# Turns of crowded count blocks in different eighths of the dense units, and another order of the head

**Trace summary.** One profiled execution on the slowest core, in us unless ns is written; L12 is line 12 of the kernel. 1 busy time (PEld: TensorE's weight loads), 2 busy tenths in 40 slices (PEclk: granted clock), 3 DMA queues, 4 the chain that ended last, 5 costly groups with the idle time before them and its releaser, 6 DMA issues.

```text
span 1666.4 us, 22455 instructions
## 1 busy us (share of the span) xinstructions
PE 1620.6 (97%) x7767; PEld 1356.8 (81%) x7767; DVE 906.5 (54%) x1698; ACT 469.6 (28%) x830; POOL 108.7 (7%) x192
## 2 busy tenths in 40 slices
PE   7999779999999999999999999999999999999997
PEld 5787457788888888889798998998989888888884
DVE  7666777736411421555343443443433688888868
ACT  3334554412111200112231231321312222222348
POOL 3111134400000000001000000000001000000000
PEclk9999799999999999999999999999999999999998
DMA  7413113457633454556420220211213233333321
GB/s 264 168 61 130 53 71 120 145 208 266 234 133 101 169 184 161 195 183 197 185 102 26 76 76 29 97 51 50 101 34 142 101 113 113 113 113 113 113 90 48
DMA packets 55920, 205.38 MB, mean 123 GB/s; under 512 B 5330, under 2 KB 13852, under 8 KB 50340
## 3 DMA queue, kind: packets, MB, share of 16 engines
q1 hardware_dynamic: 53524, 191.76, 32.6%
q0 software_dynamic: 2320, 12.58, 1.9%
HBM read 153.85 MB, written 50.47 MB: 123 GB/s over the span
## 4 chain that ended last, share of the span: by engine, by line
PE 93%; DVE 3%; issue 2%; ACT 1%; DMA 1%; DVEq 0%; SPq 0%; ACTq 0%
PE bank L1535 26%; PE bank L1405 25%; PE bank L1516 25%; PE bank L1465 11%; PE bank L1351 3%; PE bank L1378 1%; DVE key_hot L999 1%; DVE w L1059 0%; PE bank L1567 0%; DMA fc_raw<-w_fc 0%; ACT spikes L879 0%; DVE xt L1047 0%; DVE src_hot L997 0%; DVE stats L1014 0%; DMA pr_raw<-w_proj 0%
## 5 line engine op out<-in xcount | busy, mean ns | idle before, releaser
L1405 PE MATMUL bank<-w,xt 128*128 128x512 f32 x1920 | 454.4, 395 | 2.9 <-DVE w L1059 2.6
L1516 PE MATMUL bank<-x2t,fc_w 128*128 128x384 f32 (+1 forms) x2304 | 440.2, 351 | 3.9 <-ACT relu L844 3.9
L1516 PEld LDWEIGHTS bank<-x2t,fc_w 128*128 128x128 f32 x2304 | 413.2, 189 | 29.4 <-DVE fc_w L1193 3.7
L1405 PEld LDWEIGHTS bank<-w,xt 128*128 128x128 f32 x1920 | 359.5, 190 | 78.1 <-issue 3.0
L1535 PE MATMUL bank<-pr_w,hid 128*128 128x512 f32 (+1 forms) x1824 | 418.7, 390 | 0.0
L1535 PEld LDWEIGHTS bank<-pr_w,hid 128*128 128x128 f32 (+1 forms) x1824 | 338.1, 185 | 75.6
L1268 DVE TENSOR_TENSOR y<-y,bank 128x512 f32<-128x512 f32 (+1 forms) x152 | 104.3, 687 | 215.2 <-PE bank L1535 215.2
L1465 PE MATMUL bank<-z,at 128*128 128x512 f32 x800 | 187.0, 392 | 0.0
L1465 PEld LDWEIGHTS bank<-z,at 128*128 128x128 f32 x800 | 148.8, 188 | 30.2
L839 ACT ACTIVATE pr_w<-pr_raw 128x1024 fp32r<-128x1024 f32 x64 | 67.1, 1049 | 363.2 <-PE bank L1535 360.1
L1211 DVE TENSOR_TENSOR square<-relu 128x384 f32<-128x384 f32 (+1 forms) x96 | 56.9, 592 | 142.3 <-ACT relu L844 142.3
(11 more groups left out here) (128 smaller groups left out, 921.4 us busy)
## 6 DMA issues: line engine op xcount, KB each, us to landing
fc_raw<-w_fc SPq DMA_DIRECT2D x64, 512.0 KB, 4.4
pr_raw<-w_proj SPq DMA_DIRECT2D x64, 512.0 KB, 3.5
xt<-xt_dram SPq DMA_DIRECT2D x24, 1024.0 KB, 4.9
xt_dram<-xt SPq DMA_DIRECT2D x18, 1024.0 KB, 4.4
at<-at_dram SPq DMA_DIRECT2D x20, 640.0 KB, 5.3
part_dram<-rows SPq DMA_DIRECT2D x20, 512.0 KB, 3.7
rows<-part_dram SPq DMA_DIRECT2D x20, 512.0 KB, 4.5
rows<-x SPq DMA_DIRECT2D x18, 512.0 KB, 4.9
```

Of the source, the lines that this page charges most:

```text
L1405: ins = nc.tensor.matmul(bank[:, 2 * (u % 2) + q, :], xt[j][:, a, k, :], w[:, k, b, q * HALF:(q + 1) * HALF], start=(k == 0 and m == 0), s ...
L1516: ins = nc.tensor.matmul(bank[:, 4 + (c if g == 0 else j % 2), 0:n], fc_w[:, j % 2, k, a, :], x2t[g][:, k, v, c0:c0 + n], start=(k == 0 an ...
```

**Starting point.**

| What | Value |
|---|---|
| Time, median of 3 runs | 1668.78 us (1667.88 to 1669.49) |
| The profiled execution, its time and span | 1668.4 us, 1666.4 us |
| Busy share of TensorE, VectorE, ScalarE, GpSimd | 97%, 54%, 28%, 7% |
| First dense product, by the chain that ended last | at 13.58 us |
| VectorE in the head, on that chain | extents of the edges 3.42 to 5.30 us, layer norm of tile 0 to 9 us, windows of the chunks 8.78 to 11.02 us |
| Products of count blocks | first at 39.0 us, last at 330.6 us, 474 in all |

**Task.**

```python
def _sage_layer(h, edge_src, edge_dst, deg_inv, W_self, W_neigh, b):
    msg = h[edge_src]
    agg = jax.ops.segment_sum(msg, edge_dst, num_segments=h.shape[0])
    mean = agg * deg_inv[:, None]
    return h @ W_self + mean @ W_neigh + b

h = jax.nn.relu(_sage_layer(layernorm(x), src, dst, deg_inv, W_self0, W_neigh0, b0))
x = x + _sage_layer(h, src, dst, deg_inv, W_self1, W_neigh1, b1)
h = jnp.square(jax.nn.relu(layernorm(x) @ W_fc.T))
y = h @ W_proj.T
# five spiking steps on y: mem = 0.9 mem + y - reset; out = x + mean of the spikes
```

**Change tried.** Each block is cut into steps. The windows 0 to 8 get a fixed number of extra turns (8, 3, 2, 1, 1, 1, 1, 1, 1), each a step of its own with one turn; the last step of a block is a loop that takes what is left, possibly nothing. The 59 steps stand in different eighths of the units 3 to 9 of A0 and 0 to 8 of S0: up to two in a unit of A0, six in units 1 to 4 of S0, five in units 5 to 8, where before a unit of S0 held up to four blocks. The pad behind the edges grows from 8 to 56 chunks, so that a fixed turn may read past the end.

In the head, VectorE subtracts all eight low parts of the first weights (GpSimd did two of them); the edges' extents, window bounds and key columns move from before and within unit 0 to units 1 to 3; rows and weights are loaded ahead of the edges. One store near the start of the feed-forward part moves two loads back.

```diff
-PAD_CHUNKS = 8
+PAD_CHUNKS = 56
-A0_STORES = (5, 9)
+A0_STORES = (5, 7, 9)
...
-for _unit, _ks in [(A0 + 1, (6,))] + [(A0 + n, (3,)) for n in range(2, TILES)] + [(S0 + p, (0, 2, 4, 6)) for p in range(1, 8)] + [(S0 + 8, (0, 2, 4))]:
...
+EXTRA_TURNS = {0: 8, 1: 3, 2: 2, 3: 1, 4: 1, 5: 1, 6: 1, 7: 1, 8: 1}
...
+TURNS = [(i, j) for i in range(WINDOWS) for j in range(extra_turns(i) + 1)]
+STEP_SLOTS, _count = {}, 0
+for _unit, _ks in ([(A0 + 3, (5,))] + [(A0 + n, (3, 6)) for n in range(4, TILES - 1)] + [(A0 + 9, (2,)), (S0, (5, 6, 7))]
+                   + [(S0 + p, (0, 1, 2, 4, 5, 6)) for p in range(1, 5)] + [(S0 + p, (0, 2, 3, 5, 6)) for p in range(5, 9)]):
+    STEP_SLOTS[_unit] = list(zip(_ks, TURNS[_count:]))
+    _count += len(STEP_SLOTS[_unit])
...
+        def turns_of_step(engine, registers, stop, i, j):
+
+            if i % 2 == 0 and j == 0:
+                load_ranges(engine, registers, window_of(i))
+            first, end = registers[2 * (i % 2):2 * (i % 2) + 2]
+            if j > 0:
+                engine.reg_add(first, first, LOOP_CHUNKS)
+            if j < extra_turns(i):
+                engine.reg_add(stop, first, 1)
+                end = stop
...
-            sp.dma_start(dst_int[:, :, :], dst_rows.rearrange("g (h e) -> g h e", h=GROUP)).then_inc(rows_in, 16)
             load_x(0)
-            load_w(0, 0)
+            for k in range(3):
+                load_w(0, k)
+            load_x(1)
+            for k in range(3, KD):
+                load_w(0, k)
+            sp.dma_start(dst_int[:, :, :], dst_rows.rearrange("g (h e) -> g h e", h=GROUP)).then_inc(rows_in, 16)
             for i, columns in enumerate((src_cols, dst_cols)):
...
-            for k in POOL_LOW:
-                pool.wait_ge(w_high, k + 1)
-                nc.gpsimd.tensor_tensor(w[:, k, LO, :], raw_w(k), w[:, k, HI, :].bitcast(F32),
-                                        ALU.subtract).then_inc(w_low_pool, 1)
...
-            extent_of_chunks()
             norm_x(0)
-            chunks_of_windows()
             low_of_row(0, 0)
-            for k in range(2):
-                low_of_w(0, k)
-            bounds_of_windows()
-            for k in range(2, POOL_LOW[0]):
+            for k in range(4):
                 low_of_w(0, k)
             norm_x(1)
-            low_of_w(0, KD - 1)
+            for k in range(4, KD):
+                low_of_w(0, k)
             low_of_row(0, 1)
-            keys_and_ranges()
-            groups_of_targets()
             norm_x(2)
...
+                if n == 1:
+                    extent_of_chunks()
+                    chunks_of_windows()
+                elif n == 2:
+                    keys_and_ranges()
+                    groups_of_targets()
+                elif n == 3:
+                    most_groups()
...
-            def block_of_edges(i):
-                if i % 2 == 0:
-                    ranges[0] = load_ranges(pe, registers, window_of(i))
-                first, end = ranges[0][i % 2]
-                if i >= 2:
-                    pe.wait_ge(counts_copied, i - 1)
-                products_of_set(i, HEAD_SET, i + 1, start=True)
+            def step_of_edges(i, j):
+                first, end = turns_of_step(pe, registers, stop, i, j)
+                if j == 0:
+                    if i >= 2:
+                        pe.wait_ge(counts_copied, i - 1)
+                    products_of_set(i, HEAD_SET, i + 1, start=True)
                 with pe.Fori(first, end, LOOP_CHUNKS) as g:
                     for s in LOOP_SETS:
                         products_of_set(i, s, visit)
                     pe.reg_add(visit, visit, 1)
                     pe.reg_add(next_visit, next_visit, 1)
-                nc.tensor.matmul(bank[:, 4 + i % 2, 0:2], zero_w[:, :], iota[0:P, 0:2], start=False,
-                                 stop=True).then_inc(counts_summed, 1)
+                if j == extra_turns(i):
+                    nc.tensor.matmul(bank[:, 4 + i % 2, 0:2], zero_w[:, :], iota[0:P, 0:2], start=False,
+                                     stop=True).then_inc(counts_summed, 1)
...
             for p in range(TILES):
-                dense(S0, p, {k: (lambda i=i: block_of_edges(i)) for k, i in BLOCK_SLOTS.get(S0 + p, [])})
+                dense(S0, p, {k: (lambda step=step: step_of_edges(*step)) for k, step in STEP_SLOTS.get(S0 + p, [])})
```

More of the change, by code:

```diff
@@ L67 @@
 PHASE = {A0: 0, S0: 1, A1: 2, S1: 3}
-BLOCK_SLOTS = {}
-for _unit, _ks in [(A0 + 1, (6,))] + [(A0 + n, (3,)) for n in range(2, TILES)] + [(S0 + p, (0, 2, 4, 6)) for p in range(1, 8)] + [(S0 + 8, (0, 2, 4))]:
-    for _k in _ks:
-        BLOCK_SLOTS.setdefault(_unit, []).append((_k, sum(map(len, BLOCK_SLOTS.values()))))
-assert sum(map(len, BLOCK_SLOTS.values())) == WINDOWS
+EXTRA_TURNS = {0: 8, 1: 3, 2: 2, 3: 1, 4: 1, 5: 1, 6: 1, 7: 1, 8: 1}
 def window_of(i):
@@ L84, in tile_of, with extra_turns, steps_of @@
     return window_of(i) // PER_TILE
-def blocks_of(unit):
-    return [i for _, i in BLOCK_SLOTS.get(unit, [])]
+def extra_turns(i):
+    return EXTRA_TURNS.get(window_of(i), 0)
+TURNS = [(i, j) for i in range(WINDOWS) for j in range(extra_turns(i) + 1)]
[4 more added lines that the diff above has]
+    _count += len(STEP_SLOTS[_unit])
+assert _count == len(TURNS)
+def steps_of(unit):
+    return [step for _, step in STEP_SLOTS.get(unit, [])]
 def rows_of(n):
@@ L263, in gnn_ffn @@
         w_low = sem("w_low")
-        w_low_pool = sem("w_low_pool")
         w_used = sem("w_used")
@@ L340, in raw_w @@
             return w_raw[:, k, :] if k < 2 else w_landing[:, k, LO, :]
-        POOL_LOW = (5, 6)
         def w_lows(phase, k):
-            return KD * phase + k + 1 - (len(POOL_LOW) if phase or k > POOL_LOW[0] else 0)
+            return KD * phase + k + 1
         def row_target(l, n, h, q):
@@ L382, in load_ranges @@
             return values[0:2], values[2:4]
+        def turns_of_step(engine, registers, stop, i, j):
[7 more added lines that the diff above has]
+                end = stop
+            latest = CHUNKS + 2 + LOOP_CHUNKS * j
+            return (bass.RuntimeValue.of_register_unchecked(first, min_val=SET, max_val=latest),
+                    bass.RuntimeValue.of_register_unchecked(end, min_val=SET + 1, max_val=latest + 1))
         block = ctx.enter_context(nc.Block())
@@ L452, in load_bias @@
                 sp.dma_start(bias[:, :], vector.partition_broadcast(T)).then_inc(bias_in, 16)
+            load_x(0)
+            for k in range(3):
[3 more added lines that the diff above has]
+                load_w(0, k)
             sp.dma_start(dst_int[:, :, :], dst_rows.rearrange("g (h e) -> g h e", h=GROUP)).then_inc(rows_in, 16)
-            load_x(0)
-            load_w(0, 0)
             for i, columns in enumerate((src_cols, dst_cols)):
@@ L459, in _ @@
                     sp.dma_start(edge_int[a:b, i, :], columns[a:b, :]).then_inc(edges_in, 16)
[L460 to L464, removed]
             for n in range(TILES):
@@ L486, in _ @@
                     store_part(S0, p - 1)
-                for i in blocks_of(S0 + p):
-                    if i % PER_TILE == PER_TILE - 1 and i // PER_TILE >= len(A0_STORES):
+                for i, j in steps_of(S0 + p):
+                    if i % PER_TILE == PER_TILE - 1 and j == extra_turns(i) and i // PER_TILE >= len(A0_STORES):
                         store_counts(i // PER_TILE)
@@ L583, in _ @@
             load_pr(2, 0, 2)
-            store_x2(TILES - 1)
             load_fc(3, 1, 3)
             load_pr(3, 1, 3)
+            store_x2(TILES - 1)
             for g in range(2):
@@ L719, in _, with src_one_hots @@
             registers = range_registers(act, "act")
-            ranges = [None]
-            def src_one_hots(i):
-                if i % 2 == 0:
-                    ranges[0] = load_ranges(act, registers, window_of(i))
-                first, end = ranges[0][i % 2]
+            stop = act.alloc_register("act_stop")
+            def src_one_hots(i, j):
+                first, end = turns_of_step(act, registers, stop, i, j)
                 with act.Fori(first, end, LOOP_CHUNKS) as g:
@@ L738, in src_one_hots, with copy_counts @@
                     act.reg_add(visit, visit, 1)
-            def copy_counts(i):
+            def copy_counts(i, j):
+                if j < extra_turns(i):
+                    return
                 t = i // PER_TILE
@@ L762, in _ @@
             standard_deviation(0, 2)
[L763 to L767, removed]
             for n in range(1, TILES):
-                blocks = blocks_of(A0 + n)
+                steps = steps_of(A0 + n)
                 high_of_z(A0, n - 1)
@@ L774, in _ @@
                     high_of_row(0, n + 1, ACT.Copy)
[L775 to L778, removed]
+                for step in steps[0:1]:
+                    copy_counts(*step)
+                for step in steps[1:]:
+                    src_one_hots(*step)
+                    copy_counts(*step)
                 if n + 2 < TILES:
```

(99 more changed lines are left out.)

**Outcome.** Change in run time: -1.3%.

The changed kernel takes 1647.07 us (median of 4 runs, 1645.89 to 1648.68) against 1668.99 us before: a ratio of 0.987, with a 95% interval of 0.9853 to 0.9887. The two profiled spans differ by 22.3 us (1666.4 and 1644.1 us).

What follows compares the result with a forecast made beforehand. The prediction took TensorE to bound the kernel in the units of the second dense product. Its terms summed as 1668.8 - 15 (waits) - 5.5 (clock) - 3.5 (head) + 1 (late counts) = 1645 us, range 1637 to 1655.

Steps and rivals of the forecast that it cites:

- 15 us of waits in the second dense stage: Second dense product: of TensorE's 19.0 us waiting for VectorE's count one-hots, about 15 go and 4 stay.
- 1 lost: End of the count blocks: last block ends two eighths later, counts return closer to the aggregation, 1 us lost.
- main mechanism: Crowded blocks of the second dense product: spacing turns lets VectorE build behind dense work, removing about 15 us of waits.
- clock term: Crowded stretch of the second dense product: TensorE's lost clock returns, 1.9 us plus some 0.4 per turn, 5 to 6 us.
- head term: Kernel start: without GpSimd subtracting, a 2.6 us weight wait goes and the first product starts about a us earlier, 3.5 us.
- way to slower: Spaced turns wait some 0.4 us in 47 steps, clock still falls, late counts cost 5 us: 1674 us; slower 0.03.

**Why the prediction was right, and which of its terms were not.**

The forecast was 1645 us with a range of 1637 to 1655, and the changed kernel took 1647.07 us. Its terms (15 us of waits in the second dense stage, 5.5 of clock, 3.5 at the head, 1 lost) add up to 1645.8. The main mechanism was right. That the sum came out so close was in part luck: the second dense stage gave 4.7 us less idle time than was taken off, and a moved store that was priced at nothing gave 5.0.

**Main cause: the turns of a crowded block no longer run back to back.** I expected the waits for VectorE's key one-hots to go because VectorE would build behind dense products. Back to back, a turn began every 2.42 us in the profile before, and every 2.01 us in another execution of the same code at full clock, while six such products need 0.85 us at full clock and VectorE's building takes 1.86 us. (The 0.99 us that I read as the second three products of a turn are the first three.) With dense products between the turns, the waits fell from 19.0 to 4.4 us. With only this undone in the changed kernel (all turns of a block together again) the waits were back at 18.9 us and the kernel took 1659.43 instead of 1647.07 us, so spacing, net of what it brought with it, is worth 12.4 us of the 22. I had taken off 15 of the 19.0 us and left 4; 14.6 went and 4.4 stayed.

**Not all of that became time.** TensorE's idle time in S0, the second dense stage, fell only from 19.4 to 9.1 us, 10.3 us. A new wait of 2.3 us is for ScalarE: five blocks in a unit fill the one buffer of counts sooner, ScalarE waits until its store has landed (6.29 us in one case), and the source one-hots behind that copy come late. (In another execution of the same code up to there it was 3.3 us.) I had put 1 us for late counts at the end of the stage, as a delay of the aggregation; TensorE did not wait ahead of the aggregation, and the cost came earlier and was larger. With the turns spread over an otherwise unchanged kernel, 50 steps in S0 and six in most units, this wait was 7.0 us and the kernel took 1664.15 us, 5 us less than before. With three blocks in the first stage instead, and 47 steps in S0, it was 2.9 us and the time 1656.08 us. So the spread pays in full only with room between the blocks. Whether a second counts buffer would take the wait away was not tried.

**The clock term was right in kind, and its size differs from execution to execution.** I expected 5 to 6 us from the clock, read from one profile. Between the two profiles the products that S0 kept did take 5.5 us less busy time (9.2 us less, of which 3.7 us for three blocks that left), and the granted clock from 180 to 200 us went from 0.60 to 1.00, that is from 1.2 GHz in much of the stretch to 2.4 GHz. Ahead of the fall TensorE had been running short bursts of turns with waits between them. But the same old count stage, in the run with only the store moved, kept its full clock up to the last turn of the crowded block and was busy for 2.2 us less; against it the clock gives 3.3 us, and against the changed kernel with its turns together 2.3 us. In the changed kernel's profile, behind the first steps of S0, which wait 1.7 us for VectorE because they stand behind its low weights, one eighth took 2.53 us instead of 1.36; with the same waits in the run with the store put back it took 1.38 us. So 2.3 to 5.5 us is what the runs show, and my 5.5 is its upper end. The Trainium skill says on the page TensorE: Matmul & The Clock Gate, Part 1, that the throttled state is the default and that activity releases it. By that rule a denser S0 keeps the full clock, and the trace agrees (0.95 of the full rate in S0 before, 0.99 after).

**The head term was a misreading, and somewhat too large.** I took the one 2.6 us wait for a low weight to come from GpSimd subtracting beside VectorE, and let it vanish. It is the wait of the very first product for the first low weight, and it is 2.6 us in every kernel here. What did go is that the first product starts at 13.04 instead of 13.58 us, and that TensorE's idle time from there to 60 us fell from 0.9 us (0.8 to 2.1 in the four runs with the old head) to nothing. In the kernel before, VectorE's subtraction at 24.2 us, begun behind GpSimd's, took 3.12 us, where three that it began just ahead of GpSimd's took about 1.2 us each; in the new head none stands beside GpSimd. By the stage cuts the new head is worth 2.1 us, and 1.5 to 3 us over all the runs; I had booked 3.5. The Trainium skill's page SBUF — State Buffer, section "Who interferes with whom", says that a VectorE instruction with two inputs in SBUF contends with a GpSimd instruction that reads SBUF. The 3.12 us agree with that. What this contention alone costs the kernel was not tested: TensorE's own wait for GpSimd's low part was 0.3 us.

**One term was missing: the moved store, 5 to 6 us.** I saw the diff move a store behind two loads at the start of the feed-forward part and priced it at nothing, without a reason. The queue issued in order; the store waits for the last rows to be turned and split, and behind it stood the load of the fourth fc weight. That load started 21.4 us into the part before, and 10.2 us after, and the feed-forward part went from 900.9 to 895.9 us: 3.4 us less waiting of TensorE for ScalarE's relu, which stands behind that weight, and 1.8 us less busy time, because behind the wait the clock was granted at 0.68 for 5 us. With the store alone moved the old kernel took 1662.97 us (6.2 us less); with the store alone put back the new one took 1653.89 us (6.8 us more). So without this the forecast of 1645 would have stood against 1653.89 us, near the upper edge of its range.

So the sum by the two profiles is 10.3 (idle time in S0) + 5.5 (clock) + 2.1 (head) + 5.0 (store) = 22.9 us, against a difference of the spans of 22.3 us; the stages' cuts are good to about half a us, and the clock's share belongs to these two executions. Of the 9.1 us that TensorE still idles in S0, 4.4 are for VectorE and 2.3 for ScalarE; for the rest the trace names no engine.

The forecast's way to slower, that each of 47 spaced steps still waits some 0.4 us, did not happen: the spaced turns wait 2.7 us in 10 waits, the longest 0.5 us.

**What to carry to other kernels.**

Where one engine consumes in bursts what another builds at a steady pace with one buffer of lead, put the bursts apart, behind other work of the consumer (a faster builder or a deeper buffer was not tried here); then look which next single buffer the denser schedule fills, since here it gave back 2 to 7 us. In a diff, price every line on its own: a store that waited ahead of a load in the queue delayed that load by 11 us here, and one moved line was worth a quarter of this change. A clock loss read from one profile is one execution's: the same code lost 2 us less in another. A wait in a list without its time can be any wait: look up when it happens before letting it vanish.

**What the runs showed of the hardware that was not expected.**

In the changed kernel waits of 1.7, 0.5 and 0.2 us around three short sets of products at 158 to 160 us were followed by an eighth at 2.53 us (granted clock 0.50), and the next one at 1.39 us; in the run with the store put back, the same code up to there, waits of 1.8, 0.5 and 0.2 us were followed by an eighth at 1.38 us. Likewise the crowded block of the old kernel ran at half clock from its third turn on in one execution, and in another only from its ninth and last. So the clock fell in or behind a stretch of short bursts, but not at a fixed place in it.

In the kernel before, a GpSimd subtraction of 128x1024 took 5.72 us while VectorE ran three of its own, and the next one 2.94 us while VectorE's took 3.12 us (start, us, engine, line, what):

```profile
17.02 3.48 DVE L1059 TENSOR_TENSOR w<-w_landing,w 128x1024 fp32r<-128x1024 f32 x3
17.03 5.72 POOL L643 TENSOR_TENSOR w<-w_landing,w 128x1024 fp32r<-128x1024 f32 x1 [12.88 <-ACT w L714]
23.30 2.94 POOL L643 TENSOR_TENSOR w<-w_landing,w 128x1024 fp32r<-128x1024 f32 x1 [0.55 <-ACT w L714]
24.21 3.12 DVE L1059 TENSOR_TENSOR w<-w_landing,w 128x1024 fp32r<-128x1024 f32 x1 [0.20 <-ACT w L714]
```

In the run with the store alone moved the second pair did not overlap, and took 2.38 us on GpSimd and 1.21 us on VectorE.

Two runs of the same code ahead of G0 reached G0 at 329.8 and 331.1 us, so stage differences of about 1 us between two traces are not evidence.
